# Loading the weights as bf16 into their tiles, and taking their means off on GpSimd

**Profiler page.** How to read it: one execution, slowest core, us unless ns; L and a number is a source line. 1 busy time by engine, 2 the same in 40 slices (tenths; PEclk the granted TensorE clock), 3 DMA queues, 4 the chain that set the end, 5 groups by cost and what they waited for, 6 DMA issues and landing times.

```text
span 1652.1 us, 39737 instructions; the slowest of 8 cores (1644.0 to 1652.1 us)
## 1 busy us (share of the span) xinstructions
PE 1524.6 (92%) x13316; PEld 1228.1 (74%) x13316; DVE 798.3 (48%) x1644; ACT 702.5 (43%) x1620; POOL 97.8 (6%) x180
## 2 busy tenths in 40 slices
PE   5887697899999999999999999999999999999984
PEld 2566576677788788888887887887888888888862
DVE  2578565537463544626354434535352625342433
ACT  3455644334444354434443433444443333343332
POOL 4111100000000000000000000000000000000000
PEclk9998898999999999999999999999999999999997
DMA  9767868355666484854855943992782476367510
GB/s 278 239 230 230 190 184 213 141 154 181 203 201 197 160 269 147 259 177 157 257 186 177 301 175 132 287 296 83 269 279 98 159 266 236 108 217 255 205 52 26
DMA packets 73826, 325.31 MB, mean 197 GB/s; under 512 B 9135, under 2 KB 9263, under 8 KB 51104
## 3 DMA queue, kind: packets, MB, share of 16 engines
q1 hardware_dynamic: 47840, 233.85, 42.6%
q0 software_dynamic: 25792, 88.91, 17.7%
HBM read 262.78 MB, written 58.20 MB: 194 GB/s over the span
## 4 chain that ended last, share of the span: by engine, by line
PE 77%; DVE 7%; DMA 6%; DVEq 4%; issue 3%; ACT 3%; ACTq 1%; POOL 0%; SPq 0%; POOLq 0%
PE psO L1389 24%; PE psS L1366 24%; PE psE L1533 6%; PE psE L1416 6%; PE psE L1473 6%; PE psE L1342 5%; DMA vscr<-s_xk 2%; DVE s_rinv L1101 2%; DMA s_xnT<-wkt 2%; PE psE L1315 1%; DMA kscr<-s_ks 1%; DMA s_xs<-xkv 1%; DVEq L1042 1%; DVE s_st_p L1039 1%; PE psE L1544 1%
## 5 line engine op out<-in xcount | busy, mean ns | idle before, releaser
L1366 PE MATMUL psS<-s_qp,s_ktile 128*128 128x256 bf16 (+1 forms) x4352 | 553.4, 272 | 19.0 <-ACT s_qp L813 11.0
L1389 PE MATMUL psO<-s_ptb,s_vtile 128*128 128x256 bf16 (+1 forms) x4352 | 557.0, 272 | 9.0 <-DVE s_ptb L1074 9.0
L1366 PEld LDWEIGHTS psS<-s_qp,s_ktile 128*128 128x128 bf16 x4352 | 414.1, 99 | 96.3 <-issue 24.8
L1389 PEld LDWEIGHTS psO<-s_ptb,s_vtile 128*128 128x128 bf16 x4352 | 419.6, 99 | 60.1 <-issue 10.4
L823 ACT ACTIVATE s_ptb<-psS,s_cst 128x256 bf16<-128x256 f32 (+1 forms) x544 | 253.9, 470 | 336.5 <-PE psS L1366 324.2
L1094 DVE TENSOR_TENSOR s_acc<-s_acc,s_ptb 128x256 f32<-128x256 f32 (+1 forms) x528 | 220.2, 417 | 245.2 <-ACT s_ptb L823 195.0
L1533 PE MATMUL psE<-s_bw,s_xnT 128*128 128x512 bf16 x488 | 117.0, 383 | 1.5 <-ACT s_xnT L911 1.5
L1140 DVE SCALAR_TENSOR_TENSOR s_av<-psE,s_sc_a,s_cbc 128x512 f32<-128x512 f32 x60 | 45.1, 751 | 149.0 <-PE psE L1473 148.4
L1473 PE MATMUL psE<-s_wfc,s_hT 128*128 128x512 bf16 x480 | 113.4, 379 | 2.1 <-DVE s_cbc L1026 2.1
L1416 PE MATMUL psE<-s_yb,s_wv 128*128 128x256 bf16 x960 | 114.6, 273 | 0.0
L1416 PEld LDWEIGHTS psE<-s_yb,s_wv 128*128 128x128 bf16 x960 | 93.9, 98 | 10.9
(11 more groups left out here) (257 smaller groups left out, 1246.6 us busy)
## 6 DMA issues: line engine op xcount, KB each, us to landing
s_ktile<-kscr SPq DMA_DIRECT2D x84, 1024.0 KB, 6.7
s_vtile<-vscr SPq DMA_DIRECT2D x84, 1024.0 KB, 10.1
s_xs<-xkv POOLq DMA_DIRECT2D x52, 512.0 KB, 8.3
s_xb<-xq POOLq DMA_DIRECT2D x32, 512.0 KB, 8.0
out<-s_xb POOLq DMA_DIRECT2D x32, 512.0 KB, 4.4
vscr<-s_xk SPq DMA_DIRECT2D x48, 256.0 KB, 8.1
kscr<-s_ks SPq DMA_DIRECT2D x48, 256.0 KB, 7.0
yscr<-s_xh SPq DMA_DIRECT2D x15, 512.0 KB, 2.7
```

What stands on the lines that cost most here:

```text
L1366: mm = e.matmul(out=bank_of(b)[:, lo:256], lhsT=ktile[:, ko:ko + 128], rhs=qp[:, qo + lo:qo + GQ], start=c == 0, stop=c == NCH - 1)
L1389: mm = e.matmul(out=psO[:, c * GQ + lo:(c + 1) * GQ], lhsT=vtile[:, vo:vo + 128], rhs=pt_ap(m, lo), start=ms == 0 and c % 2 == 0, stop=las ...
```

**Old kernel.**

| what | value |
|---|---|
| three runs, us | 1653.16, 1659.08, 1707.2; median 1659.08 |
| profiled execution | 1653.9 us, its slowest core's span 1652.1 us |
| spans of the cores | 1644.0 to 1652.1 us, granted clock 0.975 to 0.98 |
| TensorE (PE) matmuls busy | 1524.6 us, 92% of the span |
| VectorE (DVE) busy | 798.3 us, 48% |
| ScalarE (ACT) busy | 702.5 us, 43% |
| GpSimd (POOL) busy | 97.8 us, 6%, 180 instructions |
| DMA | 325.31 MB, mean 197 GB/s |

**Computes.**

```python
x = x + _layernorm(attn(_layernorm(x), Wq, Wk, Wv, Wfc, bfc, gamma, beta))
x = x + _layernorm(ffn(_layernorm(x), base_W, base_b, shared_A, ...))

def attn(x, ...):                 # causal, one head of 1024
    q, k, v = x @ Wq, x @ Wk, x @ Wv
    att = softmax(where(causal, q @ k.T / 32, -inf))
    out = _layer_norm(att @ v + v, gamma, beta)
    return out @ Wfc + bfc

def ffn(x, ...):                  # base + shared (rank 16) + top 2 of 6 experts (rank 16)
    return base_out + shared_out + routed_out
```

**Modification.** Wq and Wk come by sixteen transfers of 128 x 1024 that convert float32 to bf16 on the way, straight into `bw` and `wfc`, with no staging slot and no cast. Wv, Wfc and base_W come the same way, four chunks (a source of 2 MB) to a transfer, and `lb` in one, issued after chosen tiles of x (`WLOADS`); the staging slots hold x alone. ScalarE's sum (`ws`) runs in place on the bf16 chunk. GpSimd takes the mean off in place, times gamma for Wfc, and VectorE keeps `cbc`, the part with beta. The row sums and beta's part are thus taken from the bf16 weights, where VectorE used the float32 ones. Several signals that came from a drain and an extra instruction (`xk_rdy`, `ks_rdy`, `xs_free`, `wgt_rdy`) now come from the producing instruction itself or from the semaphore of the bank that it frees. The diff, cut to its core:

```diff
@@ staging(): the slots hold x alone
-    items = [(k, c) for c in range(NCH) for k in ("wq", "wk")]
-    items += [("x", t) for t in range(4)]
+    items = [("x", t) for t in range(4)]
...
+WLOADS = {2: ("wv", 0), 4: ("wv", 4), 7: ("wf", 0), 9: ("wf", 4),
+          12: ("bw", 0), 14: ("bw", 4), 15: ("lb", 0)}
...
+        def k_made(e, t):
+
+            b = eb(("pt", 0, t))[1]
+            e.wait_ge(free[b], after(("pt", 0, t), b))
@@ gpsimd
+                def load_weights(kind, c):
+                    done = w_in[WSEM[kind, c]]
...
+                    if kind != "wv":
+
+                        e.wait_ge(free["S1"], after(("A1", 0, 7), "S1"))
+                    dst, src = {"wv": (wv, "wv"), "wf": (wfc, "wfc"),
+                                "bw": (bw, "basewt")}[kind]
+                    e.dma_start(
+                        out=dst[:, c * D:(c + 4) * D].rearrange(
+                            "p (c d) -> p c d", c=4),
+                        in_=dr[src][c:c + 4].rearrange("c p d -> p c d"),
+                    ).then_inc(done, 16)
...
-                for n in range(XEARLY):
+                for c in range(NCH):
+
+                    e.dma_start(out=bw[:, c * D:(c + 1) * D],
+                                in_=dr["wqt"][c]).then_inc(wqk_in[c], 16)
+                    e.dma_start(out=wfc[:, c * D:(c + 1) * D],
+                                in_=dr["wkt"][c]).then_inc(wqk_in[c], 16)
+                for n in range(4):
                     load(n)
...
+                    if stage == "pb":
+                        load_behind(NTH["x", ms])
+                        if ms in WLOADS:
+                            load_weights(*WLOADS[ms])
                     elif stage == "wd":
...
+                        e.wait_ge(wsum_rdy, ms + 1)
+                        if kind == "wf":
+                            if c == 0:
+                                e.wait_ge(small_in, 16 * 6)
+
+                            e.wait_ge(beta_in, c + 1)
+                            e.tensor_scalar(
+                                out=w, in0=w,
+                                scalar1=mean, scalar2=gamT[:, c:c + 1],
+                                op0=ALU.subtract, op1=ALU.mult).then_inc(
+                                    wgt_rdy, 1)
+                        else:
+                            e.tensor_scalar(
+                                out=w, in0=w, scalar1=mean,
+                                scalar2=None, op0=ALU.subtract).then_inc(
+                                    wgt_rdy, 1)
@@ scalar
                     elif stage == "ws":
                         kind, c = WCH[ms]
...
+                        if c % 4 == 0:
+                            e.wait_ge(w_in[WSEM[kind, c]], 16)
...
-                        e.activation(out=dst[0:np_, c * D:(c + 1) * D],
-                                     in_=xs_ap(n)[0:np_], func=AF.Copy,
+                        e.activation(out=w, in_=w, func=AF.Copy,
                                      accum_out=sm)
...
                                      func=AF.Copy).then_inc(free[b], 1)
-                        e.drain()
-                        e.activation(out=sc_a[0:1, 30:31], in_=cst[0:1, 0:1],
-                                     func=AF.Copy).then_inc(ks_rdy, 1)
@@ vector
-                    elif stage == "wd":
...
+                    elif stage == "wd" and WCH[ms][0] == "wf":
+
+                        c = WCH[ms][1]
                         e.wait_ge(wsum_rdy, ms + 1)
...
+                        e.drain()
+                        e.scalar_tensor_tensor(
+                            out=cbc[:], in0=wfc[:, c * D:(c + 1) * D],
+                            scalar=betT[:, c:c + 1], in1=cbc[:],
+                            op0=ALU.mult, op1=ALU.add).then_inc(beta_in, 1)
...
                             op0=ALU.subtract, op1=ALU.mult).then_inc(
-                                xs_free[XSLOT[n]], 1)
-                        e.drain()
-                        e.engine_nop().then_inc(xk_rdy, 1)
+                                xk_rdy, 1)
@@ tensor
-                            e.wait_ge(wq_rdy, o + 1)
-                            e.wait_ge(wk_rdy, o + 1)
+                            e.wait_ge(wqk_in[o], 32)
```

More of the change, by code:

```diff
@@ L137, in staging @@
                     items.append(("x", n))
-                elif st == "ws":
-                    items.append(WCH[n])
     slots, before, prev = [], [], []
@@ L146, in staging @@
     return items, early, slots, before, prev
+WLOADS = {2: ("wv", 0), 4: ("wv", 4), 7: ("wf", 0), 9: ("wf", 4),
+          12: ("bw", 0), 14: ("bw", 4), 15: ("lb", 0)}
+WSEM = {wl: n for n, wl in enumerate(WLOADS.values())}
 ITEMS, NEARLY, XSLOT, XUSE, XPREV = staging()
@@ L155, in schedule @@
     out = []
-    for c in range(2 * NCH):
-        out.append(("pc", 0, c))
     out.append(("A0", 0, 0))
@@ L461, in build @@
         xs_in = [sem(f"xs_in{b}") for b in range(XEARLY)]
-        xs_free = [sem(f"xs_free{b}") for b in range(XEARLY)]
-        wq_rdy = sem("wq_rdy")
-        wk_rdy = sem("wk_rdy")
+        wqk_in = [sem(f"wqk_in{c}") for c in range(NCH)]
+        w_in = [sem(f"w_in{n}") for n in range(len(WLOADS))]
         wsum_rdy = sem("wsum_rdy")
         wgt_rdy = sem("wgt_rdy")
+        beta_in = sem("beta_in")
         pst_rdy = sem("pst_rdy")
@@ L469, in build @@
         xk_rdy = sem("xk_rdy")
-        ks_rdy = sem("ks_rdy")
         vst_out = [sem(f"vst_out{b}") for b in range(2)]
@@ L509, in build @@
         SY, SH, SQ, SA, SX = range(XS, XEARLY)
-        EARLY_USES = {b: XSLOT[:NEARLY].count(b) for b in range(XEARLY)}
         def xs_ap(n):
@@ L518, in xs_ap, with xs_last @@
             return xs[:, b * D:(b + 1) * D]
+        def xs_last(b):
+            last = max(n for n in range(NEARLY) if XSLOT[n] == b)
+            return ITEMS[last][1] + 1
+        def k_made(e, t):
+            b = eb(("pt", 0, t))[1]
+            e.wait_ge(free[b], after(("pt", 0, t), b))
         def staged(n):
@@ L586, in _ @@
                     elif stage == "pt" and sbk >= NDIR:
-                        e.wait_ge(ks_rdy, ms + 1)
+                        k_made(e, ms)
                         e.dma_start(out=kscr[sbk][:, cols],
@@ L596, in _ @@
                         ).then_inc(dir_out[sbk], 16)
-                        e.wait_ge(ks_rdy, ms + 1)
+                        for t in range(ms - 3, ms + 1):
+                            k_made(e, t)
                         e.dma_start(
@@ L607, in _ @@
                         if g < NDIR:
-                            e.wait_ge(ks_rdy, 4 * g + 3)
+                            k_made(e, 4 * g)
+                            k_made(e, 4 * g + 2)
                             src = ktile[:, g * NCH * KT:(g + 1) * NCH * KT]
@@ L629, in _ @@
                         if g == 0:
-                            e.wait_ge(xs_free[SY], EARLY_USES[SY])
+                            e.wait_ge(xk_rdy, xs_last(SY))
                         else:
@@ L663, in _ @@
             def _(e):
-                srcs = {"wq": "wqt", "wk": "wkt", "wv": "wv", "wf": "wfc",
-                        "bw": "basewt", "x": "xkv"}
                 def load(n):
-                    kind, c = ITEMS[n]
                     if XUSE[n]:
-                        e.wait_ge(xs_free[XSLOT[n]], XUSE[n])
-                    if kind == "lb":
[L672 to L678, removed]
+                        e.wait_ge(xk_rdy, ITEMS[XPREV[n]][1] + 1)
+                    e.dma_start(out=xs_ap(n),
+                                in_=dr["xkv"][ITEMS[n][1]]).then_inc(
+                                    xs_in[XSLOT[n]], 16)
+                def load_weights(kind, c):
+                    done = w_in[WSEM[kind, c]]
+                    if kind == "lb":
+                        e.dma_start(out=lb[0:NH, :], in_=dr["lb"]).then_inc(
+                            done, 16)
+                        return
+                    if kind != "wv":
[7 more added lines that the diff above has]
+                    ).then_inc(done, 16)
                 def load_behind(m):
@@ L697, in _ @@
                     e.dma_start(out=o, in_=i).then_inc(small_in, 16)
+                for n in range(4, XEARLY):
+                    load(n)
                 for tag in ORDER:
                     stage, g, ms = tag
-                    if stage == "pc":
-                        load_behind(ms)
+                    if stage == "pb":
+                        load_behind(NTH["x", ms])
+                        if ms in WLOADS:
+                            load_weights(*WLOADS[ms])
                     elif stage == "wd":
-                        load_behind(NTH[WCH[ms]])
-                    elif stage == "pb":
-                        load_behind(NTH["x", ms])
+                        kind, c = WCH[ms]
+                        np_ = NH if kind == "lb" else 128
+                        mean = wst[0:np_, ms % 4:ms % 4 + 1]
+                        dst = {"wv": wv, "wf": wfc, "bw": bw, "lb": lb}[kind]
```

(37 more changed lines are left out.)

**Effect.** The kernel now needs 0.54% more time.

The changed kernel takes 1667.16 us (median of 6; before 1658.70 us, median of 6): ratio 1.0054, 95% interval 1.0036 to 1.0072. The prediction was 1642 us, range 1628 to 1658. In some executions, whatever the kernel, one die of four cores runs at a lower granted clock; every ratio here is estimated from the other executions and is not the quotient of the medians beside it, and the times of the first three experiments, whose chip had one die near 0.94 in every execution, are those of cores 4 to 7 where these were undisturbed.

A forecast was written before the change was run, and what follows sets the result against it. Only the first 203 us change: key-weight transfers bound the start, VectorE is the nearest limit from 90 to 148 us, and later matmuls fill the tensor engine. 3 + 6 + 3 + 2 = 14 us off some 1656 gives 1642 us, range 1628 to 1658.

The forecast's parts named there:

- that GpSimd's work "fits": First 203 us: 25 centrings at 2 us each cost GpSimd 50 us in 113 us, where it is busy for 17.4.
- its worst case: Converting transfers at two thirds of the rate, and GpSimd's slow centrings stalling ScalarE as well: about 1665 us.
- that VectorE would be freed: From 90 to 148 us: thirteen centrings, about 10 us, and 2 to 3 us of drains leave VectorE; half credited, 6 us.
- 3 us were forecast from 36.4 us: First 36.4 us, loading key weights: no wait for staging buffers and no cast, 31 us plus about 2; 3 us saved.
- the 2 us credited to shorter signals and more staging slots: Tiles of x get all eight staging slots and shorter signals behind each tile: 2 us saved.
- The rival that rested on slow transfers: At the start: converting transfers at two thirds rate land weights at about 48 us, 12 us late; about 1656 us.
- 3 us for group 3: From 148 to 203 us: twelve centrings, about 11 us, leave VectorE, busy for only 35.7 of 55 us; 3 us saved.

The follow-up runs named there:

- the first three experiments: Changed kernel with centrings back on VectorE, 1650.6 us; kernel before with centrings on GpSimd, 1692.8 us; changed kernel with a row-sum column per chunk, 1653.4 us.

**Why the prediction was wrong.**

A group is 256 query rows; its end is read here from the start of the reciprocal of its softmax sum, as a mean of eight cores. Unless said otherwise, the kernel before was traced on one chip, and the changed kernel and its variants on another, on which all of them and the kernel before were also timed.

**The main cause: GpSimd's 25 centrings.** They take 2.85 us each, 3.98 us with gamma, against 0.75 and 0.81 us on VectorE. With them alone put back on VectorE, and the new loads and signals kept, the kernel took 1652.47 us where the changed one took 1665.80 and the one before 1658.85, all on one chip: ratio to before 0.9959 (0.9942 to 0.9976) in place of 1.0030 (1.0013 to 1.0048). The move of the means turned a gain into a loss.

**The step that failed:** that GpSimd's work "fits", because 25 centrings at an assumed 2 us are 50 us in 113 us of a nearly idle engine, so that few would hold anything up. The size was off (25 centrings came to about 80 us: 31.8, 22.8 and 22.6 us in three groups of eight, and one of some 3 us), but the fault is in the averaging. Twelve of the 25 are asked for at the end of group 3, and there GpSimd is the slowest link: ScalarE's sum of a chunk waits for the centring four chunks back, the exponential waits in ScalarE's order behind that sum, and the tensor engine waits for the exponential (8.0 us in three waits from 150 to 215 us; 3.0 us before). With the two rings of four row-sum columns made one column for each chunk, so that ScalarE waits for no centring, and GpSimd's work unchanged, the kernel took 1655.82 us, ratio 0.9977 (0.9961 to 0.9994), and group 3 lasted 53.1 us in place of 63.0. So 10.0 of the 13.3 us between the changed kernel and the one with its centrings on VectorE go with that wait. That is more than the 5 us by which the waits for exponentials grew; after the longest of them, in the first profile of the changed kernel, the granted clock of core 5 was at 0.50 from 200 to 205 us, the lower of the tensor engine's two levels (1.00 there with ScalarE not held); what else the wait cost was not added up.

The prediction knew this path, since it named a stall of ScalarE as an addition to its worst case, but gave it only with slow transfers. That its figure for that case, 1665 us, lies near the measured time is luck: the transfers were not slow.

**A second step that failed: that VectorE would be freed.** 6 us were credited from 90 to 148 us, in the main groups 1 and 2: half of the 10 us of centrings and 2 to 3 us of drains that leave VectorE there. But GpSimd slows VectorE while both work. From the end of group 0 to the end of group 2 VectorE was busy for 62.9 us, before for 60.3: the 10.0 us of centrings were gone, but the additions into the softmax sum rose from 7.7 to 15.5 us and the normalisations of x from 6.5 to 12.0. With the centrings on VectorE they were back at 7.7 and 6.5 us, and VectorE was busy for 56.1 us. The operations do not slow evenly: on core 5, from 85 to 215 us, eight of 27 additions took 0.97 to 2.08 us and the others 0.43, and six of the eight normalisations among the centrings took 1.19 to 2.07 us in place of 0.81; the multiplication that has one input in PSUM and the statistics of x, with one input, did not change (0.69 us). With the centrings on VectorE, groups 1 and 2 lasted 29.0 and 36.8 us; with them on GpSimd, held or not, 32.8 to 33.0 and 39.0. That is 6 us, and the tensor engine's waits for normalised x there are 6.6 us with the centrings on VectorE and 11.4 us with them on GpSimd (core 5, 78 to 150 us); in that stretch VectorE waits for no load, so loads that come late behind GpSimd's centrings are not the reason. Of the 6 us, 3.9 are left at the end of group 3 between the kernel whose sums are not held and the one with its centrings on VectorE, and 3.3 in their times; these 3.3 and the 10.0 us above make up the 13.3.

The Trainium skill, "SBUF — State Buffer", section "Who interferes with whom", says that VectorE contends with GpSimd for a shared pair of ports when it takes two inputs from SBUF or runs a two-port mode, which copies and `tensor_scalar` can; the trace agrees in which operations slowed: the addition has two SBUF inputs, and the normalisation is a `tensor_scalar`. It does not show every such operation slowed: the six additions from 189 to 211 us took 0.43 us with GpSimd at work throughout.

**The terms that held.** At the start, 3 us were forecast from 36.4 us; the last weight lands at 32.2 us with no cast behind it and is used at 32.4 us, 4 us before that, and the first group ends 5 us sooner (77.3 against 82.6 us). That is the sum of these 3 us and the 2 us credited to shorter signals and more staging slots; what these two gave by themselves was not measured. The rival that rested on slow transfers, with the weights landing at 48 us, did not come. The 6 us of groups 1 and 2 did come with the centrings on VectorE at 0.48 to 0.55 us in place: the two groups were then 5.7 us shorter than before (29.0 + 36.8 against 31.0 + 40.5 us). So the size was right by luck: it came with the rest of the change (bf16 in place took 3.4 us off the 13 centrings there; what gave the rest was not isolated), and not from the move to GpSimd, with which the two groups were half a us longer than before (33.0 + 39.0 us).

**The term that failed in any form:** 3 us for group 3. Even with the centrings on VectorE this group lasted 55.1 us, and 53.1 us with them on GpSimd and ScalarE not held; before, 53.8. And of the 9.5 us that the kernel with its centrings on VectorE is ahead at the end of group 3, about 3 are left at the end of group 5 (362.6 against 365.9 us, from different chips); groups 4 and 5 took 6 us longer than before. What gave that back was not isolated. In means of eight cores the tensor engine's waits for exponentials there rose from 1.0 to 4.5 us, VectorE's for loads and stores of x from 15.4 to 20.3 us, and ScalarE's for stores of keys from 4.2 to 7.3 us, so late transfers are a candidate that no run tested.

**What to carry to other kernels.**

Before work goes to an idle engine, look at where its instructions are asked for and not at its share of the span: count those that fall in the densest stretch, price them there, and follow who waits for the last of them. Ask also what the engine that is to be freed will lose while the other works beside it: here it lost 13.3 us and was relieved of 10.0. A ring of buffers in front of a slow consumer hands its pace to the producer, and to all that stands behind the producer's instruction in its engine's order; a few more columns of a row-sum tile took most of that wait away here. Taking the operation from bf16 in place cut it by a third on its old engine, from 0.75 to 0.49 us.

**What the runs showed that had not been expected.**

On the chip of the result the slowest core ran part of the time at a granted clock between the tensor engine's two levels of 1.2 and 2.4 GHz. Windows of core 7 of the changed kernel (from:to and length in us; busy us and instructions of PE, PEld, DVE, ACT and POOL; then clock, DMA share, GB/s):

```profile
195.00:200.00 5.00, 2.06 (x16) 1.44 (x14) 0.23 (x1) 2.00 (x4) 5.00 (x3) 0.81 0.01 3
200.00:205.00 5.00, 3.61 (x18) 2.60 (x19) 0.85 (x2) 3.01 (x9) 5.00 (x3) 0.50 0.00 0
...
230.00:235.00 5.00, 5.00 (x40) 4.14 (x39) 2.64 (x5) 2.31 (x6) 0.53 (x1) 0.81 0.26 70
...
310.00:315.00 5.00, 5.00 (x59) 4.48 (x56) 2.15 (x11) 1.90 (x6) 0.00 (x0) 1.00 0.00 0
```

At 200 us, behind a stop of the tensor engine, the clock is 0.50, the lower level. Around that it is 0.81 from 148 to 308 us, on cores 6 and 7 of that execution alone, and at least one pair of cores was at a mean clock near 0.96 in each of the six executions there. It cost about 9 us on those cores: core 7 took 170.3 us from group 3's reciprocal to group 5's, core 5 161.1 us. The same kernel on the other chip:

```profile
die 0 (median of its cores): 1663.7 us, clock 0.974
die 1 (median of its cores): 1656.0 us, clock 0.975
```

It was slower than before there too (ratio 1.0030), with no core's mean clock under 0.972, so the stretch can widen the loss but is not needed for it. What brings it was not found. The Trainium skill, "TensorE: Matmul & The Clock Gate", section "Seeing it yourself", tells of a limiter that takes a whole die to 13/16 of the clock, 0.81, while three of its cores run dense matmuls. The number is the same, but here it held two cores of four, and all eight cores ran dense matmuls at 1.00 from 600 to 1600 us.

The centrings show no gain on GpSimd from bf16: 2.85 us from float32 and from bf16 alike, while on VectorE they went from 0.75 us (float32 staging) to 0.49 us (bf16 in place). The Trainium skill, "GPSIMD Engine Reference", section "4.1 Engine selection", calls an elementwise operation with one input roughly line-rate there; here it was 5.8 times VectorE's time (2.84 to 0.49 us), so the measurement decides.
